# Eight projection groups of the second layer's values moved to later stages, keys loaded in quarters, maxima from 64-row products

**Trace summary.** One profiled execution on the slowest core, in us unless ns is written; L12 is line 12 of the kernel. 1 busy time (PEld: TensorE's weight loads), 2 busy tenths in 40 slices (PEclk: granted clock), 3 DMA queues, 4 the chain that ended last, 5 costly groups with the idle time before them and its releaser, 6 DMA issues.

```text
span 633.3 us, 9353 instructions; the slowest of 8 cores (618.6 to 633.3 us)
## 1 busy us (share of the span) xinstructions
PE 557.2 (88%) x3511; PEld 409.1 (65%) x3511; DVE 371.3 (59%) x499; ACT 230.1 (36%) x440; POOL 190.2 (30%) x165
## 2 busy tenths in 40 slices
PE   1899989999999999999999978978789898999553
PEld 1777767676766666655555578977656676767432
DVE  4775666566567665178788654563673464666402
ACT  3432422231121111377778454540103343442230
POOL 1622041004221100010116733321235585783210
PEclk9899999999999999999999898976858999999755
DMA  8467443433379862578681229696369281100001
GB/s 241 137 230 209 152 138 134 143 133 125 132 185 271 207 160 67 125 190 195 164 242 44 91 94 304 173 218 137 121 197 212 64 213 64 70 1 1 10 2 38
DMA packets 49359, 89.20 MB, mean 141 GB/s; under 512 B 4815, under 2 KB 25423, under 8 KB 45149
## 3 DMA queue, kind: packets, MB, share of 16 engines
q1 hardware_dynamic: 49309, 88.55, 49.9%
HBM read 60.58 MB, written 27.93 MB: 140 GB/s over the span
## 4 chain that ended last, share of the span: by engine, by line
PE 58%; DVE 10%; ACT 5%; issue 3%; DMA 2%; POOL 1%; POOLq 0%; DVEq 0%; ACTq 0%; SPq 0%
PE ctx_acc L756 16%; PE att_pair L1283 10%; PE att_outs L1239 10%; PE att_pair L1159 5%; DMA ffn_raw<-w2T 2%; PE ctx_tops L708 2%; ACT att_probs L1077 2%; PE ffn_y L1558 2%; PE recur_z L2014 2%; DVE att_sums L1095 2%; PE out_acc L1347 2%; PE ffn_z L1545 2%; PE att_sum_ps L1246 1%; DVE att_fold L579 1%; ACT ctx_out_hi L666 1%
## 5 line engine op out<-in xcount | busy, mean ns | idle before, releaser
L1077 ACT ACTIVATE att_probs<-att_pair 128x540 f32<-128x540 f32 x192 | 106.3, 625 | 78.7 <-PE att_pair L1283 76.3
L1283 PE MATMUL att_pair<-att_q_stack,att_k_stack 97*128 97x270 f32 (+2 forms) x512 | 91.2, 310 | 8.1 <-ACT att_probs L1077 6.8
L1283 PEld LDWEIGHTS att_pair<-att_q_stack,att_k_stack 97*128 97x128 f32 (+2 forms) x512 | 71.4, 194 | 35.0 <-ACT att_probs L1077 28.9
L1239 PE MATMUL att_outs<-att_probs,att_v 128*32 128x270 f32 (+1 forms) x768 | 73.7, 409 | 0.0
L1095 POOL TENSOR_TENSOR att_sums<-att_sums,att_probs 128x540 f32<-128x540 f32 x46 | 62.7, 1364 | 23.2 <-ACT att_probs L1077 19.4
L1095 DVE TENSOR_TENSOR att_sums<-att_sums,att_probs 128x1080 f32<-128x1080 f32 x46 | 62.7, 1363 | 11.7 <-ACT att_probs L1077 9.4
L1133 DVE TENSOR_TENSOR kept_x<-kept_x,att_pair 128x540 f32<-128x540 f32 x60 | 43.0, 717 | 34.1 <-PE att_pair L1159 32.3
L996 POOL MEMSET att_k_stack<- 1x2048 f32 (+1 forms) x14 | 25.5, 1822 | 109.3 <-DMA k_lo<-ctx_out_lo 60.8
L756 PE MATMUL ctx_acc<-ctx_w_hi,ctx_x_hi 128*128 128x512 f32 x128 | 55.1, 430 | 0.0
L756 PE MATMUL ctx_acc<-ctx_x_hi,ctx_w_hi 128*128 128x512 f32 x128 | 53.7, 420 | 0.7 <-DVE ctx_out_lo L564 0.7
L756 PE MATMUL ctx_acc<-ctx_w_hi,ctx_x_lo 128*128 128x512 f32 x128 | 50.4, 393 | 0.0
(11 more groups left out here) (248 smaller groups left out, 1004.0 us busy)
## 6 DMA issues: line engine op xcount, KB each, us to landing
k_lo<-ctx_out_lo SPq DMA_DIRECT2D x32, 256.0 KB, 2.4
v<-ctx_out_rows SPq DMA_DIRECT2D x32, 256.0 KB, 3.0
att_k_stack<-k_hi SPq DMA_DIRECT2D x32, 256.0 KB, 6.1
att_v<-v SPq DMA_DIRECT2D x8, 1024.0 KB, 11.0
att_k_stack<-k_hi SPq DMA_DIRECT2D x16, 512.0 KB, 10.7
ctx_x_in<-ctx SPq DMA_DIRECT2D x4, 1024.0 KB, 7.4
k_hi<-ctx_out_hi SPq DMA_DIRECT2D x16, 256.0 KB, 2.1
att_k_stack<-k_lo SPq DMA_DIRECT2D x16, 256.0 KB, 5.9
```

The costliest lines, as they stand in the source:

```text
L1077: act.activation(out, ring[X % len(ring)].rearrange("p (n t) -> p n t", n=2)[:, :, 0:TQ], ACT.Exp, scale=layer.scale).then_inc(self.probs_ ...
L1239: ins = pe.matmul(self.outs[h * HD:(h + 1) * HD, 0:TQ], self.v_sb[:, n % 2, kt, h * HD:(h + 1) * HD], new[:, h * TQ:(h + 1) * TQ], start=( ...
L1283: ins = pe.matmul(ring[X % len(ring)][:, h % 2 * TB:h % 2 * TB + TQ], k_st[s][0:rows, u * P:(u + 1) * P], q_st[s][0:rows, h, :], start=(s ...
```

**Timings so far.**

- time, median of 3: 632.85 us (631.72 to 633.78)
- profiled execution: 635.07 us, span of its slowest core 633.3 us
- TensorE matmuls: 557.2 us busy (88%)
- VectorE: 371.3 us (59%)
- ScalarE: 230.1 us (36%)
- GpSimd: 190.2 us (30%)
- transfers: 89.20 MB, 141 GB/s

**Computes.**

```python
q = layernorm(x) @ Wq0.T;  k0, v0 = layernorm(ctx) @ Wkv0.T     # 1024 queries, 2048 keys, D = 512
x = x + softmax(q k0' * s) v0 @ Wo0.T + bo
x = x + silu(x @ W1.T + b1) @ W2.T + b2                         # DFF = 2048
q1 = layernorm(x) @ Wq1.T + bq; k1, v1 = layernorm(ctx) @ Wk1.T + bk, ... @ Wv1.T + bv
x = x + softmax(q1 k1' * s) v1 @ Wo1.T + b_o
U = (layernorm(x) @ W_in.T + b_in) @ Bmat
s[t] = silu(s[t-1] @ A.T) + U[t]
out = x + s @ Cmat + mean(program_probs) @ W_prog.T + b_prog
```

**Change tried.** Blocks 3 and 4 of layer 1's values, eight groups, leave the context. Their tokens and weights stay in memory (class `Late`), and the groups run later: group 0 ahead of the last part of attention 0's output projection, 1 and 2 in feed-forward, 3 and 4 in the query stage, 5 to 7 spread beside the first sixteen maxima steps of layer 1. Both attentions (class `Flow`) load keys in quarters of 512 keys for all heads of a round, into three slots. Layer 1's maxima come from the queries as the query stage leaves them and the high parts of the keys, loaded once more as they lie: one 64-row product for each of two heads, on different rows of the array. Queries of round 0 now go through DRAM, and no longer by copies inside SBUF. Values of rounds 0 and 1 are loaded in two halves.

```diff
+LATE_FROM = 3
+NLATE = (KB + 1 - LATE_FROM) * RT
...
-        self.groups += [(n, b, m) for n in (self.K1, self.V1) for b in range(1, self.NB) for m in range(KC)]
+        self.groups += [(self.K1, b, m) for b in range(1, self.NB) for m in range(KC)]
+        self.groups += [(self.V1, b, m) for b in range(1, LATE_FROM) for m in range(KC)]
...
-                places += [j] * (b == KB or m != (3 if n == self.K0 else 0))
+                places += [j] * (b >= LATE_FROM or n == self.V0 or m != 3)
             else:
-                places += [j] * (1 + j % 2 if n == self.K1 else 2)
+                places += [j] * 2
...
-        self.KEYS_AT = at((self.K1, 3, 0))
-        self.keys_at = {self.KEYS_AT + 2 * i: i for i in range(first.NH)}
-        self.keys_at.update({self.first_of[self.V1] + 1 + i: first.NH + i for i in range(first.EARLY - first.NH)})
+        self.KEYS_AT = at((self.K1, 3, 1))
+        self.keys_at = {self.KEYS_AT + 5 * i: i for i in range(first.EARLY)}
...
-            if j == self.KEYS_AT + 12:
+                self.first.load_chunk(sp, self.keys_at[j])
+            if j == self.first_of[self.V1] + 2:
+                sp.wait_ge(self.acc_done, self.last_of[self.K1] + 1)
                 self.rows_in_dram(sp, self.last_of[self.V0])
                 self.first.load_values(sp, 0)
-            if j == self.first_of[self.V1]:
-                sp.wait_ge(self.acc_done, self.last_of[self.K1] + 1)
-            if j == self.first_of[self.V1] + 8:
+            if j == self.first_of[self.V1] + 5:
...
+class Late(Stage):
...
+    FROM = (LATE_FROM - 1) * RT
...
+    def multiply(self, pe, i, first=0, behind=3 * KC):
+
+        if first == 0:
+            wait(pe, self.kept, i - 1)
+        b, t = divmod(i, RT)
+        for step in range(first, behind):
+            kc, s = divmod(step, 3)
+            lhsT, rhs = split3([x[:, kc, t * P:(t + 1) * P] for x in self.xt[b]], [w[:, kc, :] for w in self.w])[s]
+            ins = pe.matmul(self.acc[i % 2][:, :], lhsT, rhs, start=(step == 0), stop=(step == 3 * KC - 1))
+        if behind == 3 * KC:
+            ins.then_inc(self.acc_done, 1)
+
+    def keep(self, act, i):
+
+        act.wait_ge(self.acc_done, i + 1)
+        wait(act, self.stored[i % 2], 16 * (i // 2))
+        act.activation(self.rows[i % 2][:, :], self.acc[i % 2][:, :], ACT.Copy).then_inc(self.kept, 1)
+
+    def store(self, sp, i):
+
+        sp.wait_ge(self.kept, i + 1)
+        sp.dma_start(self.v[:, :, self.FROM + i, :], self.rows[i % 2][:, :].rearrange("p (g d) -> p g d", g=KC)
+                     ).then_inc(self.stored[i % 2], 16)
+
+    def in_dram(self, sp, behind):
+
+        for slot in range(2):
+            sp.wait_ge(self.stored[slot], 16 * len(range(slot, behind, 2)))
...
+class Flow(Attention):
+
+
+
+    BEGUN = 5
+    QUARTER = KT // 4
+    CHUNKS_OF_KEYS = 4 * KC
...
+        c = 4 * g + kt // self.QUARTER
+        t = kt % self.QUARTER
+        return self.k_st[c % self.NSLOT][s][0:self.layer.stacks[s][0], h, t * P:(t + 1) * P]
...
+            pe.wait_ge(self.k_high_loaded[g % 2], 16 * (g // 2 + 1))
+
+    def step_operands(self, g, h, kt):
+
+        rows = slice(h * self.HD, (h + 1) * self.HD)
+        return self.k_high[g % 2][rows, kt * P:(kt + 1) * P], self.natural.o[0][rows, g, :]
...
+    def load_chunk(self, sp, c):
+
+        parts = {"hi": 0, "lo": 1}
+        if c >= self.NSLOT:
+            sp.wait_ge(self.scores_ready, self.NP * self.QUARTER * (c - self.NSLOT + 1))
+        g, first_key = c // 4, c % 4 * self.QUARTER * P
+        for n, (rows, kp, _, _) in enumerate(self.layer.stacks):
+            for first, part in kp:
+                src = self.k[parts[part]][:, g, first_key:first_key + self.QUARTER * P].rearrange("(h p) t -> p h t", p=self.HD)
+                sp.dma_start(self.k_st[c % self.NSLOT][n][first:first + self.HD, :, :].bitcast(F32), src
+                             ).then_inc(self.k_loaded[c % self.NSLOT], 16)
+
+    def load_high(self, sp, g):
+
+        if g > 1:
+            sp.wait_ge(self.small_full, self.place_of(self.USES * (g - 2) + KT - 1) + 1)
+        sp.dma_start(self.k_high[g % 2][:, :].bitcast(F32), self.k[0][:, g, :]).then_inc(self.k_high_loaded[g % 2], 16)
...
+    def load_sooner_values(self, sp, g):
+
+        sp.dma_start(self.v_st[g][:, 0:Late.FROM, :], self.v[:, g, 0:Late.FROM, :]).then_inc(self.v_loaded[g], 16)
+
+    def load_later_values(self, sp, g):
+
+        sp.dma_start(self.v_st[g][:, Late.FROM:KT, :], self.v[:, g, Late.FROM:KT, :]).then_inc(self.v_rest[g], 16)
...
+        for c in range(self.NSLOT, self.CHUNKS_OF_KEYS):
+            if not self.first_elsewhere and c % 4 == 0:
+                self.shift(sp, c // 4, before)
+            self.load_chunk(sp, c)
+            g, quarter = divmod(c, 4)
+            if not self.first_elsewhere and quarter == 0 and g + 1 < KC and g:
+                self.load_high(sp, g + 1)
+            if quarter == 3 and g:
+                if g + 1 < KC:
+                    sp.wait_ge(self.pv_done, KT * g)
+                    self.load_values(sp, g + 1)
...
+    def load_sooner(self, sp):
+
+        self.load_high(sp, 0)
+        self.load_chunk(sp, 0)
+
+    def start(self, sp):
+
+        late = self.rest
+        sp.wait_ge(self.q_stored, 32)
+        self.load_queries(sp, 0)
+        late.store(sp, 4)
+        self.load_chunk(sp, 1)
+        self.load_sooner_values(sp, 0)
+        self.beside.load(sp)
+        late.store(sp, 5)
+        self.load_high(sp, 1)
+        late.store(sp, 6)
+        self.load_chunk(sp, 2)
+        late.store(sp, 7)
+        self.load_queries(sp, 1)
+        self.load_sooner_values(sp, 1)
+        late.in_dram(sp, NLATE)
+        self.load_later_values(sp, 0)
+        sp.wait_ge(self.ready, self.NSLOT + self.QROWS)
+        self.shift(sp, 0, None)
+        self.load_later_values(sp, 1)
+        for g in range(2, KC):
+            self.load_queries(sp, g)
+
+    def beside_step(self, pe, i):
+
+        left = NLATE - self.BEGUN
+        for at in range(left * 3 * KC * min(i, KT) // KT, left * 3 * KC * min(i + 1, KT) // KT):
+            self.rest.multiply(pe, self.BEGUN + at // (3 * KC), at % (3 * KC), at % (3 * KC) + 1)
+        if i == self.BEFORE - 1:
+            pe.wait_ge(self.rest.kept, NLATE)
...
+            for i in range(self.BEGUN, NLATE):
+                self.rest.keep(act, i)
...
+            if kc == KC - 1 and self.rest is not None:
+                pe.wait_ge(self.attention.outs_read, KC)
+                self.rest.multiply(pe, 0)
...
+            self.late.multiply(pe, 1)
         pe.wait_ge(self.x_split, KC)
         for f in range(FC + self.LAG):
             if f < FC:
                 hidden(f)
+            if f == 1 and before is None:
+                self.late.multiply(pe, 2)
...
+            self.late.multiply(pe, 3)
...
+            self.late.multiply(pe, 4)
...
-            if m == 0 and self.straight(before):
-                act.wait_ge(self.hi_ready, 1)
-                self.attention.take_queries(lambda dst, src: act.activation(dst, src, ACT.Copy), "hi", self.o[0], (0,))
+        if before is None:
+            self.late.keep(act, 4)
...
-            ([], [attention0, out0], [feed.load_first]),
-            ([], [feed, modulation], [attention1.load_early]),
-            ([attention1.load_first_values], [queries1], []),
-            ([attention1.load_second, product.load, attention1.load_second_values], [attention1, out1], []),
+            ([], [flow0, out0], []),
+            ([], [feed, modulation], []),
+            ([flow1.load_sooner], [queries1], []),
+            ([], [flow1, out1], []),
```

More of the change, by code:

```diff
@@ L227, with __init__ @@
     PLACE = (0, 1, 2, 0, 1)
-    def __init__(self, nc, part, top, aside, A, K, rows, x_rows, weights, out, first):
+    def __init__(self, nc, part, top, above, A, K, rows, x_rows, weights, out, first, late):
         self.A, self.K, self.rows, self.x_rows, self.weights, self.out, self.first = A, K, rows, x_rows, weights, out, first
@@ L1106, in gpsimd, with work @@
         self.lay_rows(pool, range(self.EARLY, self.NSLOT))
+        self.work(pool, before)
+    def work(self, pool, before):
         for n in range(KC):
@@ L1117, in gpsimd @@
                         stage.split(pool)
-                if n == KC - 1 and u == self.LATE_UNIT and before is None:
+                if n == KC - 1 and u == self.LATE_UNIT and self.following is not None:
                     self.following.split_first(pool)
@@ L1168, in product, with wait_for_step, keys, values @@
         ins.then_inc(self.small_full, 1)
+    def wait_for_step(self, pe, g, heads, kt, before):
+        if kt == 0:
+            self.wait_for_heads(pe, g, heads, before)
+    def step_operands(self, g, h, kt):
+        rows = self.layer.max_rows
+        return self.k_st[self.slot(g, h)][0][0:rows, kt * P:(kt + 1) * P], self.q_st[g][0][0:rows, h, :]
+    def keys(self, g, h, s, kt):
```

(131 more changed lines are left out.)

295 lines of the change are left out of this document (184 added, 111 removed).

**Predicted.** TensorE was taken to bound the kernel: 632.85 - 21.9 + 7.7 = 618.7, then about -1.5 for keys in quarters and dropped query copies, predicted as 617 us, 8 times in 10 between 609 and 628.

**Outcome.** Slower: a run takes 6.2% more time than it did.

The changed kernel takes 671.35 us (669.53 to 708.23, 9 runs), the kernel before 632.7 us beside it: ratio 1.0621, 95% interval 1.0591 to 1.065, slower. The slowest core's span grew from 633.3 to 670.2 us. Some executions of any kernel here are longer, with part of the cores at a lower granted clock (708.23 us is one), and ratios and intervals leave them out.

The account below looks back on a forecast made before the run.

Parts of the forecast that it names:

- Eight groups leave the context, -21.9 us: In the context stage, bound by TensorE, taking out eight projection groups saves their own length, 21.9 us.
- folds closer together have room on VectorE: In the context stage, as many fold steps stand closer, at most two to a group, which VectorE has room for.
- The groups at the seams, +7.7 us: Cost of the groups' 21.9 us not hidden in TensorE's waits, from attention 0's output to layer 1's maxima: +7.7 us.
- The stage of the maxima, +2 us: Groups 5 to 7 beside layer 1's maxima cost +2 us, if the clock, 0.51 there, rises with the work.
- The strongest way to a slower kernel: Layer 1's first shift behind 5.9 MB, attention 11 us late, groups 0 to 4 poorly hidden at low clock: 634 us.
- the groups' 8.2 us: In the maxima stage, 8.2 us of matmuls from groups 5 to 7 fit beside sixteen folds of 13.1 us.
- The clock half of this way: If the clock stays near half, groups 3 and 4 cost 5.5 us each and hide 5.4.
- Keys in quarters, -1.5 us: Fewer bytes needed before an attention can begin, together with the queries' copies into the stack going: about -1.5 us.
- 64-row products: In layer 1's maxima, two 64-row products side by side should take TensorE less than two 128-row ones; no size given.

**Why the prediction was wrong.**

It said 617 us, faster by 2.5 per cent; the kernel became slower by 6.2. The main cause: in layer 1's attention the one queue that issues all transfers stood at the wait for a row of maxima, 13.7 us in one round, while key slots and the buffer of the high keys (the high parts of the keys, loaded once more for the maxima) lay free for the transfers behind that wait. The high keys then left 2.7 us behind the shift, the 2 KB transfer of that row, and landed 8.4 us later; TensorE stood 10.6 us, and the matmuls after it ran at half clock. With that wait and its shift moved behind two quarters of keys and the high keys, and nothing else changed, the kernel took 650.45 us: the ratio fell from 1.0621 to 1.0249.

- **Eight groups leave the context, -21.9 us: right in kind, 2.8 too much.** The start of attention 0 moved from 263.4 to 244.3 us, by 19.1. The forecast said that folds closer together have room on VectorE. In the chain of waits of the kernel after, a group of layer 1's keys takes 4.04 us (181.3 to 197.5 us) where a fold of 1.28 us stands between its matmuls, and a group behind them, with no fold in the chain, 3.84 us (217.0 to 232.4 us). If all sixteen key groups pay these 0.20 us, that is 3.2 us, an estimate; that this is where 2.8 us went was not tried.
- **The groups at the seams, +7.7 us: right in sum, partly by luck.** With three quarters of their matmuls left out the time fell by 5.3 us; scaled to all twelve, an estimate, they cost 7.1 us. The parts lie otherwise than the forecast had them: on the same scale the stages of attention 0's output and feed-forward give 5.5 us for 4.2 and the queries 0.9 for 1.5, and the maxima nothing for 2, since there TensorE only waited longer. In the query stage two groups came in and the stage still became 2.6 us shorter; the queries' copies into the stack had gone from it, and no run took that apart.
- **The stage of the maxima, +2 us: wrong, it was +11.4.** The strongest way to a slower kernel that the forecast named was this one: the shift behind 5.9 MB of other transfers, the attention 11 us late. The transfers were indeed busy 0.91 of the time, but that the number came so near is luck: the longer of the two waits was for the next round's high keys, a wait that the forecast didn't name, 7.6 us on the slowest core (median of the cores 5.6), and the shift had 2.8 (2.5). The rest is the steps themselves: sixteen took 1.05 us each (443.7 to 460.5) for 0.82, 3.7 us in all, with TensorE busy 16.75 of these 16.80 us, so the groups' 8.2 us did not fit beside the folds. The clock half of this way did not come: the granted clock was 1.00 beside the three groups. The forecast gave a slower kernel 6 in 100, and this way's price alone was not enough for a slower kernel. On top of the kernel with the wait moved, where this stage took 34.7 us, two orders were tried. With the shift issued ahead of what isn't needed yet, and the high keys a stage sooner, the stage fell to 24.4 us, 2.6 more than the 21.8 before the change: near to the forecast's 2. When only the high keys and the stores were put ahead of the weights, the maxima ended 8.8 us earlier than in the changed kernel and the attention began 4.7 us later (481.54 for 476.82): 16.7 us of waiting for 2 KB, which the queue issued behind the weights, a quarter of keys and round 1's queries and values. By the Trainium skill's DMA: Bandwidth & Descriptors, Queues, rings and completion order, each DMA engine takes descriptors in the order of its ring. The trace agrees: those 2 KB took 12.1 us to land.
- **Keys in quarters, -1.5 us: the step that failed most.** The forecast counted the bytes needed before an attention can begin, and priced nothing inside the attentions, neither the order of the queue there nor the high keys that it now carries as well. The two attentions grew by 40.6 us. Three slots of a quarter hold three quarters of a round, where the slots of whole heads held two rounds in layer 0 and three in layer 1; so each transfer that is late by more than two quarters stops TensorE. Attention 0, with 2 and 3 MB of values and weights put in front of a key quarter, grew by 7.1 us; with the weights moved away it fell from 103.0 to 96.7 us, against 95.1 before. Attention 1, with the shift's wait in front of a quarter and of the high keys, grew by 33.5 us; on the slowest core TensorE waited in it 21.2 us for high keys and 3.7 us for a quarter.
- **64-row products: a gain that the forecast left out of its sum, and that is none.** The two products of a step take 0.32 us for 0.31 and 0.45 before, in turn. But the eight score matmuls after them take 1.21 us for 1.02, so a pair of key tiles takes 2.91 us for 2.84. Most pairs of tiles are alike; one of them in the chain of waits of the kernel before:

```profile
516.93 1.01 PE att_pair L1283 x8
517.95 0.31 PE att_pair L1159 x2
518.26 1.06 PE att_outs L1239 x8
519.32 0.45 PE att_pair L1159 x2
519.77 1.02 PE att_pair L1283 x8
```

And one in the chain of the kernel after:

```profile
532.83 1.21 PE att_pair L1295 x8
534.04 0.32 PE att_pair L1144 x2
534.36 1.06 PE att_outs L1254 x8
535.42 0.32 PE att_pair L1144 x2
535.74 1.21 PE att_pair L1295 x8
```

The Trainium skill's TensorEngine Tiling (Array Packing), Key Properties, has a rule for it: a change of the tiling mode drains TensorE, and not only the tile. The trace fits, with 0.19 us more for the eight matmuls behind each pair. The kernel after has the comparison in itself, too: once a round the eight score matmuls stand between the products that turn the maxima round, with no 64-row product on either side, and there they take 1.01 us, as before the change.

```profile
501.26 0.69 PE att_pair L1148 x5
501.95 1.01 PE att_pair L1295 x8
```

No run here took the switch away alone, and it can't be a price on everything that stands between 64-row products: the eight value products do, and take 1.06 us in both kernels. For the 64-row products the high keys are loaded once more, 4 MB in all, and it was those loads that TensorE waited for.

With the order of the transfers mended in both attentions and ahead of the second, and the groups, quarters and 64-row products as they were, the kernel came to a ratio of 1.0015, with attention 1 still 13.5 us longer than before. Part of that can be read: TensorE still waits for high keys, up to 6.7 us at once on one core. In the kernel with only the wait moved, half clock followed such waits (0.94 over the round). How much each is worth stays open, and so does whether attention 1 with three slots can reach its old time at all.

**What to carry to other kernels.**

Work that is moved into gaps is the easy half of a sum; write the issue order of each queue down for one whole round, with the wait in front of each entry, and ask of every entry whether something behind it is free to go. A shallower ring changes the deadline of everything in the same queue, also of transfers that have nothing to do with it. A small transfer on the critical path needs its place ahead of bulk that isn't due, and where a stage's transfers are busy 0.9 of the time, mending one wait may only move it, as it did here.

**What the runs showed of the hardware.**

- A wait of 10.55 us cost more than itself: behind it eight score matmuls took 2.10 us and then 1.21, the eight value products 2.00 and then 1.06, half and full clock, 1.2 and 2.4 GHz. The Trainium skill's TensorE: Matmul & The Clock Gate, Part 1, has it that the clock is throttled by default and released by activity; the trace agrees. The window of that round has a granted clock of 0.83, of 0.94 in the kernel whose wait was 1.3 us, and before the change 1.00.
- The other way round, matmuls of real work put between maxima kept the clock: 0.51 in that stage before, 1.00 from 443.7 to 460.5 us in the kernel after, until it waited, and 0.61 in the same stage (440.1 to 452.3 us) with three quarters of these matmuls left out.
- The first 2 KB shift landed 4.3 us after its issue in the kernel after, and 12.1 us in the one that had over 3 MB issued in the 8 us ahead of it.
